# Matmul groups of a transformer-style layer cut into pieces of six to eight and dealt over the attention steps

**Profile.** The page is one execution under the profiler, slowest core; times in us unless marked ns, Lnnn a source line. Parts: engine busy times, 40 slices in busy tenths (PEclk is TensorE's granted clock), DMA queues, the critical chain, the costliest instruction groups (busy, mean ns, idle before and its releaser), DMA issues.

```text
span 1559.5 us, 25960 instructions; the slowest of 8 cores (1550.6 to 1559.5 us)
## 1 busy us (share of the span) xinstructions
PE 1319.6 (85%) x6396; PEld 452.0 (29%) x6396; DVE 1385.6 (89%) x2338; ACT 1327.9 (85%) x1515; POOL 753.3 (48%) x840
## 2 busy tenths in 40 slices
PE   3676769889898899779998799888997899889858
PEld 2221223223232233223332233222332233223224
DVE  5699989899999899998988799998999899898974
ACT  4788989889899899889989799888998899888842
POOL 3211102596137751496134942496326941497582
PEclk9887889999999999999999999999999999999979
DMA  8998366686844354512763145512653135233632
GB/s 239 194 164 168 81 142 148 134 141 145 248 119 136 82 175 143 136 34 79 238 144 82 54 142 174 111 62 88 211 134 82 55 132 179 82 98 106 209 116 81
DMA packets 156116, 206.23 MB, mean 132 GB/s; under 512 B 123139, under 2 KB 123139, under 8 KB 143110
## 3 DMA queue, kind: packets, MB, share of 16 engines
q1 hardware_dynamic: 154438, 185.71, 40.3%
q0 software_dynamic: 1536, 18.88, 9.3%
HBM read 170.99 MB, written 37.76 MB: 134 GB/s over the span
## 4 chain that ended last, share of the span: by engine, by line
issue 33%; PE 26%; DVE 18%; POOL 13%; ACT 5%; DMA 4%; DVEq 1%; SPq 0%; POOLq 0%; ACTq 0%
PE pacc L662 19%; DVE srow L686 6%; DVE srow L682 6%; PE sg L593 5%; POOL x_r L1038 3%; ACT srow L805 2%; DVE st L704 2%; POOL xrT L981 2%; DMA wbuf<-wscr 2%; POOL xkT L993 2%; DVE st L705 2%; PE pacc L653 1%; POOL tmp L1004 1%; POOL optT L1045 1%; POOL rs_t L946 1%
## 5 line engine op out<-in xcount | busy, mean ns | idle before, releaser
L805 ACT ACTIVATE srow<-srow,nm 128x2048 f32<-128x2048 f32 x404 | 808.5, 2004 | 63.2 <-DVE srow L686 62.4
L686 DVE TENSOR_SCALAR_CACHE_REDUCE srow<-sg,nm 128x1024 f32<-128x1024 f32 x404 | 506.8, 1280 | 28.9 <-PE sg L593 25.8
L682 DVE TENSOR_SCALAR_CACHE_REDUCE srow<-sg 128x1024 f32<-128x1024 f32 x404 | 483.8, 1221 | 19.1 <-PE sg L593 13.5
L593 PE MATMUL sg<-kb,qb 64*128 64x512 bf16 x2048 | 320.2, 390 | 133.5 <-DVE srow L686 71.2
L805 ACT ACTIVATE x_ln<-x_ln,nm 128x2048 f32<-128x2048 f32 x108 | 216.9, 2008 | 43.8 <-DVE x_ln L686 43.8
L662 PE MATMUL pacc<-wbuf,optT 128*128 128x512 bf16 x928 | 220.9, 381 | 1.7
L662 PE MATMUL pacc<-hT,wbuf 128*128 128x512 bf16 x768 | 199.5, 406 | 8.4 <-DMA wbuf<-wscr 2.7
L1031 POOL TENSOR_TENSOR opb<-tmp,alpha 128x512 bf16<-128x512 f32 x56 | 58.2, 1044 | 277.1 <-DVE alpha L770 210.4
L662 PE MATMUL pacc<-xkT,wbuf 128*128 128x512 bf16 x544 | 139.0, 402 | 36.6 <-ACT tmp L878 26.8
L593 PEld LDWEIGHTS sg<-kb,qb 64*128 64x128 bf16 x2048 | 63.4, 94 | 365.2 <-issue 365.2
L682 DVE TENSOR_SCALAR_CACHE_REDUCE x_ln<-sg 128x1024 f32<-128x1024 f32 x108 | 132.0, 1222 | 30.4 <-PE sg L593 29.3
(11 more groups left out here) (94 smaller groups left out, 1479.6 us busy)
## 6 DMA issues: line engine op xcount, KB each, us to landing
wbuf<-wscr SPq DMA_DIRECT2D x91, 1024.0 KB, 5.7
x_r<-x_in SPq DMA_DIRECT2D x50, 512.0 KB, 7.9
out_tm<-x_r SPq DMA_DIRECT2D x64, 256.0 KB, 2.7
wscr<-wpk POOLq DMA_DIRECT2D x14, 1024.0 KB, 12.8
hscr<-kb SPq DMA_DIRECT2D x24, 256.0 KB, 8.0
x_ln<-x_in SPq DMA_DIRECT2D x8, 512.0 KB, 11.9
srow<-x_in SPq DMA_DIRECT2D x6, 512.0 KB, 18.3
srow<-wscr SPq DMA_DIRECT2D x3, 1024.0 KB, 5.3
```

Of the source, the lines that this page charges most:

```text
L593: mm = e.matmul(sg[(2 * n + ab) % 3][:, h * 512:(h + 1) * 512], qb[r0:r0 + 64, qo:qo + 128], kb[r0:r0 + 64, ko + h * 512:ko + (h + 1) * 51 ...
L682: e.tensor_scalar(s_rows(r, 0), src, 1.0, BIG, op0=OP.mult, op1=OP.min, accum_out=col).then_inc(s_row, 1)
L686: e.tensor_scalar(s_rows(r, 1), src, 1.0, nm[:, (r % 4) * 2:(r % 4) * 2 + 1], op0=OP.mult, op1=OP.min, accum_out=col).then_inc(s_row, 1)
L805: e.activation(s_full(r), s_full(r), AF.Exp, bias=nm[:, (r % 4) * 2 + 1:(r % 4) * 2 + 2], scale=-1.0, accum_out=zb[:, zc:zc + 1]).then_inc ...
```

**Starting point.**

| what | value |
| --- | --- |
| median of 3 runs | 1563.74 us (1560.8 to 1564.34) |
| profiled execution, span of its slowest core | 1559.5 us |
| VectorE (DVE) busy | 1385.6 us, 89% |
| ScalarE (ACT) busy | 1327.9 us, 85% |
| TensorE (PE) busy | 1319.6 us, 85% |
| GpSimd (POOL) busy | 753.3 us, 48% |
| one score tile out, first half and second half (DVE) | 1221 and 1280 ns |
| exponential of one row, and its accumulator read (ACT) | 2004 and 200 ns |
| copy of a G bank by ACT, 330 to 1350 us | 24 of 621 ns |

**Reference program.**

```python
def _L0_attn_ref(x, w_in, b_in, w_out, b_out):
    x_proj = (x @ w_in.T + b_in).reshape(b, l, h, -1)      # h = 16 heads of 64
    q, k, v = jnp.split(x_proj, 3, axis=-1)
    att = jnp.einsum('blhd,bmhd->blmh', q, k) * scale
    att = jax.nn.softmax(att, axis=2)
    opt = jnp.einsum('blmh,blhd->blhd', att, v).reshape(b, l, d)
    return opt @ w_out.T + b_out
...
    x_prev = jnp.concatenate([jnp.zeros((B, 1, C), x.dtype), x[:, :-1, :]], axis=1)
    xr = mu_r * x + (1.0 - mu_r) * x_prev
    xk = mu_k * x + (1.0 - mu_k) * x_prev
    r = jax.nn.sigmoid(jnp.einsum('btc,dc->btd', xr, W_r))
    k = jnp.einsum('btc,dc->btd', xk, W_k)
    k_act = jnp.square(jax.nn.relu(k))
    out = r * jnp.einsum('btc,dc->btd', k_act, W_v)
...
x = x + _L0_attn_ref(_layernorm(x, axis=-1), ...)
x = x + _L0_ffn_ref(_layernorm(x, axis=-1), ...)
```

**Change tried.** Groups no longer stand whole at fixed steps. A list of groups for each window is dealt into steps: each step has room for 7 to 8 matmuls on average (9 in the first 17 steps of window 7), a group's matmuls run on into the next step, and a rule says from which step on a group may begin. F groups may begin every 4/3 step. The Q groups stand between O and F or between F and R, in part, and no longer all at the end of the window; in window 0 the Q groups of window 1 are dealt in as well. Six filling matmuls are issued only in steps that got no piece. R and G groups alternate. `mixr` is cut into its 8 halves, each placed one step behind the end of an F group. All G groups but those of the last window are copied out by ScalarE, and GpSimd multiplies and adds. The R tiles take other `tmp` buffers.

```diff
-CAST_ORDER = (4, 5, 6, 7, 0, 8, 9, 10, 12, 11, 13, 2, 3, 1)
+CAST_ORDER = (4, 5, 6, 7, 0, 8, 9, 2, 10, 12, 11, 13, 3, 1)
...
+def units(label):
+    return (-1 if label[0] in ("V", "O") else 0, 8)
+def window_list(w):
+    a = w - 1
+    v = [("V", a, h, lt) for h in range(2) for lt in range(4)]
+    o = [("O", a, h, lt) for lt in range(4) for h in range(2)]
+    f = [("F", a, b, 0) for b in range(8)]
+    r = [("R", a, h, lt) for h in range(2) for lt in range(4)]
+    g = [("G", a, h, lt) for h in range(2) for lt in range(4)]
+    rg = r[:2]
+    for k in range(6):
+        rg += [g[k], r[k + 2]]
+    rg += g[6:]
+    def q(n, lo, hi):
+        return [("Q", n, d, 0) for d in range(lo, hi)]
...
+    if w == 3:
+        return v + o + q(3, 4, 8) + q(4, 0, 4) + f + rg + q(4, 4, 8)
...
+ROOM = ((14, 2), (15, 2), (15, 2), (29, 4), (8, 1), (7, 1), (29, 4), (8, 1))
+def room(s):
+    w, i = s // 64, s % 64
+    if w == 7 and i < 17:
+        return 9
+    a, b = ROOM[w]
+    return (i + 1) * a // b - i * a // b
...
+def may_begin(label, s, done):
+    what, a, b, c = label
+    if what == "V":
+        return s >= (64 * (a + 1) if a < 7 else 448 + 10)
+    if what == "O" and a == 7:
+        return s >= 448 + 54
+    if what == "O":
+        return s >= done.get(("V", a, 1, c), 999) + 4
+    if what == "F":
+        return s >= done.get(("O", a, 1, 3), 999) + 12 + (4 * b) // 3
+    if what == "R":
+        return s >= done.get(("F", a, 7, 0), 999)
+    if what == "G":
+        return s >= done.get(("F", a, 7, 0), 999) + 2
+    if what == "K" and a == 0:
...
+def lay_out():
+    left = [(label, w) for w in range(NWIN) for label in window_list(w)]
+    parts = [[] for _ in range(513)]
+    done, now = {}, None
+    for s in range(512):
+        n = room(s)
+        while n > 0:
+            if now is None:
+                ok = [(label, w) for label, w in left if s >= 64 * w and may_begin(label, s, done)]
+                if not ok:
+                    break
+                left.remove(ok[0])
+                now = [ok[0][0], units(ok[0][0])[0]]
+            label, m = now
+            k = min(n, units(label)[1] - m)
+            parts[s].append((label, m, m + k))
+            n -= k
+            now = [label, m + k]
+            if m + k == units(label)[1]:
+                done[label] = s
+                now = None
+    if now is not None:
+        label, m = now
+        parts[511].append((label, m, units(label)[1]))
+        done[label] = 511
+        now = None
+    for label, w in left:
+        parts[511].append((label,) + units(label))
+        done[label] = 511
+    return parts, done
...
+        put(64 * (a + 1) + 2, "alpha", a)
         for lt in range(4):
-            put(56 + lt, "xload", w, lt)
-    else:
-        last_block(put)
+            put(done["O", a, 1, lt] + 2, "ln2", a, lt)
+        for lt in range(4):
+            put(done["O", a, 1, lt] + 4, "norm", "ln2", a, lt)
+        last = done["O", a, 1, 3]
+        for lt in range(4):
+            put(max(last + 1, done["O", a, 1, lt] + 5), "mixk", a, lt)
+        for b in range(8):
+            put(done["F", a, b, 0] + 1, "mixr", a, b // 2, b % 2)
+        for lt in range(4):
+            put(done["G", a, 1, lt] + 2, "xload", a + 1, lt)
...
-def post_groups(put, w, late):
-    put(1, "alpha", w)
-    for half in range(2):
-        for lt in range(4):
-            put(4 * half + lt, "grp", "V", w, half, lt)
-    for lt in range(4):
-        for half in range(2):
-            put(10 + 2 * lt + half, "grp", "O", w, half, lt)
-        put(12 + 2 * lt, "ln2", w, lt)
-        put(14 + 2 * lt, "norm", "ln2", w, lt)
-    turn = {0: 20, 1: 20, 3: 24}.get(w, 18)
-    for lt in range(4):
-        put(max(turn, 15 + 2 * lt), "mixk", w, lt)
-    if w == 6:
-        late = -1
-    for lt in range(4):
-        put(27 + late + 2 * lt, "mixr", w, lt)
-    for c in range(8):
-        put(30 + late + c, "grp", "F", w, c, 0)
-    for half in range(2):
-        for lt in range(4):
-            put(38 + late + 8 * half + lt, "grp", "R", w, half, lt)
-            put(42 + late + 8 * half + lt, "grp", "G", w, half, lt)
...
+    parts, done = lay_out()
+    items = step_items(done)
+    for s in range(512):
+        p, mh = s // 2, s % 2
+        order.append(("score", p, mh))
+        while pend:
+            order.append(("ev",) + pend.pop(0))
+        order.append(("rowb", p, mh))
+        if mh == 0 and p > 0:
+            order.append(("exp", 2 * p - 1))
+        if mh == 1:
+            order.append(("exp", 2 * p))
+        if s >= 64 and not parts[s]:
+            order.append(("fill", p))
+        for label, m0, m1 in parts[s]:
+            if len(pend) >= 2:
                 order.append(("ev",) + pend.pop(0))
-            order.append(("rowb", p, mh))
-            if mh == 0 and p > 0:
-                order.append(("exp", 2 * p - 1))
-            if mh == 1:
-                order.append(("exp", 2 * p))
-            if w > 0 and not any(item[0] == "grp" for item in at[i]):
-                order.append(("fill", p))
-            for item in at[i]:
-                add(item)
+            order.append(("mm", label, m0, m1))
+            if m1 == 8:
+                pend.append(label)
+        order.extend(items[s])
...
-        return tb((k + 2) % 4)
+        return tb(k % 4)
...
+                if m0 == units(label)[0]:
+                    if g < 5:
...
+                    if g >= 2:
+                        e.wait_ge(*ev(g - 2))
...
-                for m in range(8):
+                for m in range(max(m0, 0), m1):
...
-                mm.then_inc(s_grp, 1)
+                if m1 == 8:
+                    mm.then_inc(s_grp, 1)
+                    done = g + 1
...
-                elif what == "G" and (b == 1 or a == 7):
+                elif what == "G" and a == 7:
                     k = 4 * b + c
                     e.wait_ge(*ev(gno[("R", a, b, c)]))
                     e.wait_ge(s_grp, g + 1)
-                    t = tr(k) if a < 7 else v7(k)
+                    t = v7(k)
                     e.scalar_tensor_tensor(t, t, 1.0, pacc[g % 2][:, :],
                                            op0=OP.add, op1=OP.mult).then_inc(BF[g % 2], 1)
-                    if a == 7:
-                        e.wait_ge(*ev(g))
-                        xh = xr_[c][:, b * 512:(b + 1) * 512]
-                        e.tensor_tensor(xh, t, xh, op=OP.add).then_inc(s_fin7, 1)
+                    e.wait_ge(*ev(g))
+                    xh = xr_[c][:, b * 512:(b + 1) * 512]
+                    e.tensor_tensor(xh, t, xh, op=OP.add).then_inc(s_fin7, 1)
...
-                elif what == "G" and b == 0 and a < 7:
-                    n = 4 * a + c
+                elif what == "G" and a < 7:
+                    n = 8 * a + 4 * b + c
                     if n >= 2:
                         e.wait_ge(s_gu, n - 1)
                     e.wait_ge(s_grp, g + 1)
@@ -892,9 +971,9 @@
                     elif k >= 4:
                         e.wait_ge(s_fin, 8 * a + k - 3)
                     elif k < 2:
+                        e.wait_ge(s_ka, 8 * (a + 1))
+                    else:
                         e.wait_ge(s_xr, 8 * (a + 1))
-                    else:
-                        e.wait_ge(s_ka, 8 * (a + 1))
                     e.wait_ge(s_grp, g + 1)
                     e.activation(tr(k) if a < 7 else v7(k), pacc[g % 2][:, :], AF.Tanh, scale=0.5).then_inc(BF[g % 2], 1)
...
-                _, w, lt = item
-                for hf in range(2):
+                w, lt = item[1], item[2]
+                halves = item[3:] if w < 7 else (0, 1)
+                for hf in halves:
                     k = 8 * w + 2 * lt + hf
...
-                for hf in range(2):
+                for hf in halves:
                     e.wait_ge(s_m, 16 * w + (8 + 2 * lt if w < 7 else 2 + 4 * lt) + hf + 1)
                     e.tensor_tensor(tile3(xrT, hf, lt), tmix(hf), h2(hf, lt, -1), op=OP.add).then_inc(s_xr, 1)
-                if lt == 3:
+                if lt == 3 and halves[-1] == 1:
...
-                    if b == 0:
-                        n = 4 * a + c
-                        e.tensor_tensor(tr(k), tr(k), fvt(n % 2), op=OP.mult).then_inc(s_gm, 1)
-                        e.tensor_tensor(xh, xh, fvt(n % 2), op=OP.add).then_inc(s_gu, 1)
-                        e.wait_ge(s_gm, n + 1)
-                        e.wait_ge(s_gu, n + 1)
+                    n = 8 * a + k
+                    e.tensor_tensor(tr(k), tr(k), fvt(n % 2), op=OP.mult).then_inc(s_gm, 1)
+                    e.tensor_tensor(xh, xh, fvt(n % 2), op=OP.add).then_inc(s_gu, 1)
+                    e.wait_ge(s_gm, n + 1)
+                    e.wait_ge(s_gu, n + 1)
                     e.tensor_tensor(xh, tr(k), xh, op=OP.add).then_inc(s_fin, 1)
```

More of the change, by code:

```diff
@@ L49, in window_groups @@
     if w == 0:
[L50 to L53, removed]
+        out = []
         for d in range(8):
[L55 to L99, removed]
@@ L100, in window_groups @@
```

(184 more changed lines are left out.)

**Effect.** New time over old: 1.035, so slower.

The changed kernel took 1617.89 us (median of 4 runs, lowest 1614.38) against 1562.27 us before; the ratio is 1.035, with 1.0331 to 1.037 as its 95% interval. It is 55 us slower, where 1524 us were forecast. One of the four executions took 1693.24 us, with a granted clock of 0.80 to 0.81 on the cores of one die against 0.95 on the others; the ratios leave such executions out, and where a kernel had one, the median of its other executions stands in brackets behind its time (here 1617.06).

What follows compares the result with a forecast made beforehand. VectorE was taken to bound the steps. About 35 of 54 us of score waits, 10 of 16.4 and 2 or 3 of 13.8 come back: about 45 us less, less some 5 for new waits, giving 1524 us, range 1498 to 1553.

Steps and rivals of the forecast that it cites:

- The step of the prediction that failed: In every step, matmuls dealt at seven to eight stay below VectorE's pace; some 5 us lost to new waits.
- the forecast's 2.5 us: VectorE's cost per step: two score tiles of 1221 or 1280 ns, about 2.5 us.
- the 5 us for held banks: Some 5 us taken off the gain for new waits where cut groups hold a bank longer.
- The waits that the forecast named: Middle of kernel: ScalarE waiting for GpSimd's squares before F copies, 26.3 us; statistics waiting for the residual add, 13.8 us.
- The products moved off VectorE: VectorE loses 24 gated products, 16.4 us, of which about 10 come back since ScalarE is nearly as full.
- the largest term of the forecast: Middle of kernel: of VectorE's 54 us of waits for scores, about 35 come back.
- its two gains: Middle: about 10 us from gated products off VectorE; about 35 plus 2 or 3 us from waits.
- The rival that was named: ScalarE becomes the limit, GpSimd falls behind in F and G stretches, TensorE stops more; about 1580 us; slower: 0.10.

**Why the prediction was wrong.**

**The main cause: a bank wanted too early.** TensorE fills two PSUM banks with groups in turn, and ScalarE's list has one place for a copy out of a bank in each step, between two exponentials of 2.0 us. With whole groups, one in a step, a bank filled at the end of a step is copied at the start of the next and wanted only after the scores of the one after that, more than a full step of 2.47 us later. A group that is cut and ends one or two matmuls behind the scores is followed at once by the next, which wants the bank whose copy belongs to this very step. If ScalarE is in an exponential, TensorE stands until it and the copy of 0.6 us are through, and the next scores stand behind it. TensorE's waits for copies grew from 22.9 to 127.4 us in 1020 us of the middle, VectorE's waits for scores from 57.7 to 120.1. With each group issued whole in the step of its last matmul, all other work in the same order and the filling matmuls back at 444, the kernel took 1544.2 us instead of 1617.9: the cutting cost 74 us, more than the whole loss of 55. With the second cause below taken away in both kernels it cost 62. Where the cut stands decides: in two kernels that differ in nothing else (both with plain transfers for the transposing ones), the cut after the seventh matmul was 133 us slower than the cut after the first (1714.3 and 1581.2 us), and TensorE waited 161.0 us for copies against 55.8. How much a cut costs besides this wait is open: the cut after the first was still 37 us above whole groups, with other transfers and fewer filling matmuls. A copy placed in ScalarE's list right behind the end of a cut group was not tried.

**The step of the prediction that failed.** The forecast said that the matmuls, dealt at seven to eight a step, stay below VectorE's pace, and took off 5 us for cut groups that hold a bank longer. The first half counts TensorE's work, and it nearly held: steps of seven or eight matmuls without a wait mostly took 2.3 to 2.5 us, against 2.29 or 2.41 us for a pair of tiles of VectorE when nothing stops it (tiles start 1.14 to 1.15 or 1.20 to 1.21 us apart; the forecast's 2.5 us added up durations that overlap). TensorE's smaller busy time, 1291.6 us after 1319.6, says nothing for it: the filling matmuls fell from 444 to 174, 67.7 us of busy time. The mis-sized term is the second, the 5 us for held banks: TensorE waited 93 times for a copy. Five waits of 5.3 to 6.7 us, 29.8 together, belong to the second cause; the other 88 took 1.1 us on average, 98 us in the middle alone. It could have been had from the trace of before: a copy starts when an exponential of 2.0 us ends, and a group's first matmul may now come 0.6 us plus one matmul of about 0.23 us (eight take 1.83 us) behind the start of the scores.

**A second cause, not forecast.** The token shift that the F groups read comes in four pieces a window on GpSimd, 6.3 us each. The first two were put one step behind the last O group, and the statistics of the last tile two steps, so GpSimd did two pieces ahead of the scale that ScalarE's norm waits for (from 694.49 to 707.02 us in one window, while the statistics were ready at 698.04). ScalarE stood 26.3 us in six windows, with copies behind it; in that window TensorE then waited 5.36 us for a bank and VectorE 6.78 us for scores. With the two pieces one step later this wait went, and the kernel took 1599.8 us, 18 less; 20.2 us of waits for the end of the shift came in its place. With whole groups the same repair was worth 8 us.

**What held, and what did not.** The waits that the forecast named did go: ScalarE's for squares before an F copy, 26.3 us, and the statistics' for the residual add, 13.8 us, have no row in the changed kernel. The products moved off VectorE were set at 10 us; with the products given back to VectorE the changed kernel was 17 us slower (14 when each is measured against the kernel before that ran beside it). With whole groups the kernel was 1.4% faster than the kernel before, and with the shift later as well 1.9%. But the largest term of the forecast, 35 of 54 us of VectorE's waits for scores, did not come back even there: they were 57.7 us before, 61.4 with whole groups and 53.7 with both repairs. Once a window TensorE still stopped ahead of the first F group, now for the end of the shift (19.8 us, up to 4.57 at a time; 8.0 us before). Of the 29.7 us by which the span of the kernel with both repairs is shorter, 20.9 are less work of VectorE (1385.6 to 1364.7 us busy) and 8.8 less idle time. The forecast had 10 of the one and 37 to 38 of the other, so it had the sizes of its two gains the wrong way round, and 1524 us was some 12 us too low even for that kernel.

**The rival that was named.** It expected slower through GpSimd, behind in every F and G stretch, at 1580 us. The way was right and the reason wrong: GpSimd's squares held ScalarE back for 0.7 us in the middle, once. GpSimd mostly waited for ScalarE: 96.5 us before the first product of a G group and 77.1 us before the squares, from 330 to 1350 us.

**Why the banks are two.** The Trainium skill, "PSUM — Partial Sum Buffer", section "PSUM: the matmul accumulator", gives 8 banks of 2 KiB for each partition. Three score tiles of 1024 floats (4 KiB) take six of them and the two banks for groups the rest, so by that page there is no third bank to hide the copy; no run here shows it, and a smaller score tile was not tried.

**What to carry to other kernels.**

When work is cut finer to even out an engine, write down for each shared buffer when it is full, where its copy stands in the other engine's list, and how soon after that it is wanted again. Work that evens out in a sum of busy times can still cut the slack of two buffers used in turn: here from more than a step to the 0.8 us (an estimate from 0.6 us of scores and one matmul) into which a copy of 0.6 us must fit. Nor is a wait that goes away a gain by itself: ask which wait ends last once it is gone, as here the end of the shift. If groups have to be cut, a cut that lets the next one start late in the step is far cheaper than one that lets it start right behind the scores, and small items that another engine waits for belong ahead of the long ones.

**What was unexpected of the hardware.**

- One and the same cut, moved by six matmuls, was worth 133 us of 1581, though the busy time of TensorE was the same (1292.1 and 1292.9 us).
- In the stretch shown the loss came in every second step: the scores of the cut after the seventh were 4.04 and 2.46 us apart (790.88, 794.92, 797.38). Both rows of a pair become ready in the same step, so ScalarE does two exponentials in a row and is late with the copy between them, and then waits 1.46 us for VectorE.
- 28 products of 682 ns off VectorE, 19 us of work, were worth 14 to 17 us, although 28 copies of 0.6 us on ScalarE and two GpSimd passes each took their place.
- A long wait of TensorE cost more than its length. After the wait of 5.36 us before 710.53 in the changed kernel the granted clock was 0.50 from 710 to 713 us, the 1.2 GHz level, and the first five matmuls took 2.29 us; from 600 to 620 us, with waits of 1.72 and 1.30 us in it, it was 1.00, and six matmuls took 1.46.
